# Local attention in one megakernel: new PSUM banks for every stage, row-split transposes, another step order

### What does this kernel compute?

```python
def _layer(x, wqkv, qs, ksc, wo, lg, lb, w1, b1, w2, b2):
    h = shift_token(x)                      # channels 64..127 come from the token before
    q, k, v = jnp.split(h @ wqkv, 3, axis=-1)
    ...                                     # to heads
    q = l2norm(q) * qs
    k = l2norm(k) * ksc
    q, k = rotary_xpos(q, k)
    o = local_attention(q, k, v)            # own window and the one before, causal, softmax
    x = x + o @ wo
    h = shift_token(x)
    h = (h - h.mean(-1)) / jnp.sqrt(h.var(-1) + 1e-05) * lg + lb
    a, g = jnp.split(h @ w1 + b1, 2, axis=-1)
    return x + (a * jax.nn.gelu(g)) @ w2 + b2
```

### What was edited?

It rewrites the last block's banks, buffers and step lists; what is computed stays.

- PSUM banks are given to each stage by tables; each of the four projections has its own bank (4, 6, 3, 5), and the four pairs' scores alternate between banks 0, 1 and 2, 3. `freed` waits for the last earlier reader of a bank.
- Keys and queries are turned in two groups per unit and probabilities in two, each of 16 transposes of 64 rows to 64 columns; rows 0 to 63 go to one bank and rows 64 to 127 to another.
- The shift products run for the shifted channels 64 to 127 only; the other channels are read from `xm` in SBUF, so statistics and normalisation take four halves in place of two tiles.
- Two `z_out` copies of 512 columns take the place of four of 256; there are four buffers of probabilities in place of two, and three `hT` in place of two.
- The step lists are new, n runs from -2 to 19, and a unit is spread over more steps: its feed-forward output comes in step m + 4 in place of m + 2. The end of the block (`finish`, `finish_apply`) is spread over steps 15 to 19.

```diff
+        QK_BANK = (4, 6, 3, 5)
+        V_BANK = (4, 5)
+        X_BANK = 1
+        TURN_QK = ((4, 2), (6, 7))
+        SCORES = ((0, 1), (2, 3), (0, 1), (2, 3))
+        TURN_P = ((7, 6), (1, 0))
+        Z_BANK = (7, 5)
+        OUT_BANK, SHIFT_BANK, NORMED_BANK, FFN_BANK = 5, 2, 4, 6
+        HIDDEN = ((1, 0), (3, 7))
...
+        def freed(eng, *uses):
+
+
+            for ready, count, m in uses:
+                if live(m):
+                    eng.wait_ge(ready, count)
+                    return
...
+            def turn_qk(m, half_):
...
+                for j in range(2):
+                    for b_ in range(2):
+                        for t in range(TB):
+                            for r in range(2):
+                                rows = slice(r * DH, (r + 1) * DH)
+                                o = (j * PAIRS1 + 2 * half_ + b_) * P
+                                c = (j * 2 + b_) * P + t * DH
+                                mm = pe.transpose(bank(TURN_QK[half_][r])[:, c:c + DH], qk[m % 2][t][rows, o:o + P],
+                                                  ident[rows, rows])
...
+            def turn_probs1(m, half_):
...
+                for a in range(2):
+                    for h in range(2):
+                        for t in range(TB):
+                            for r in range(2):
+                                rows = slice(r * DH, (r + 1) * DH)
+                                mm = pe.transpose(turned_probs(half_, r)[:, (a * 2 + h) * TB + t, :],
+                                                  p1[2 * half_ + a][rows, h, t, :], ident[rows, rows])
...
-                o = bank(6)[:, S:2 * S].rearrange("p (t d) -> p t d", t=TB)
-                pe.matmul(o[:, :, 0:64], ident[:], xm[s][:, :, 0:64], start=True, stop=True, skip_group_check=True)
-                pe.matmul(o[:, :, 64:P], shift[:], xm[s][:, :, 64:P], start=True, stop=False, skip_group_check=True)
...
+                o = shifted()
+                pe.matmul(o, shift[:], xm[m % 2][:, :, DH:P], start=True, stop=False, skip_group_check=True)
...
+            def mid_parts(m, t):
+
+                return xm[m % 2][:, t, 0:DH], shifted()[:, t, :]
...
+                for t in range(TB):
+                    for k, part in enumerate(mid_parts(m, t)):
+                        last = dve.tensor_scalar(hn[:, t, k * DH:(k + 1) * DH], part, mv[:, 0, t, 0:1], rstd[:, 0, t:t + 1],
+                                                 ALU.subtract, ALU.mult)
```

The step lists of the change for PE, DVE, ACT and POOL:

```diff
+                project1(n, 2)
+                turn_probs1(n - 2, 0)
+                turn_probs1(n - 2, 1)
+                turn_qk(n - 1, 0)
+                turn_qk(n - 1, 1)
+                turn_x(n + 1)
+                project1(n, 3)
+                scores1(n - 1, 1)
+                turn_normed(n - 3)
+                scores1(n - 1, 0)
+                ffn_out(n - 4)
+                project1(n + 1, 0)
+                values1(n - 2, 0)
+                scores1(n - 1, 3)
+                values1(n - 2, 1)
+                project1(n + 1, 1)
+                scores1(n - 1, 2)
+                attn_out(n - 2)
+                hidden(n - 3, 1)
+                shift_mid(n - 2)
+                project_v(n, 1)
+                hidden(n - 3, 0)
+                project_v(n - 1, 0)
...
+                normalise1(n - 2, 0)
+                normalise1(n - 2, 3)
+                residual_mid(n - 3)
+                rotate(n, 1)
+                stats_mid(n - 3)
+                normalise1(n - 2, 2)
+                gate(n - 4)
+                normed_mid(n - 3)
+                probs_out(n - 2, 0)
+                rotate(n, 2)
+                norm_floor(n, 1)
+                probs_out(n - 2, 1)
+                query_scales(n - 1)
+                neg_max(n - 1, 1)
+                neg_max(n - 1, 0)
+                rotate(n, 3)
...
+                residual_out(n - 4)
+                norm_floor(n, 0)
+                normalise1(n - 1, 1)
+                neg_max(n - 1, 3)
+                rotate(n + 1, 0)
+                neg_max(n - 1, 2)
...
+                expo(n - 1, 3)
+                square(n + 1, 1)
+                expo(n - 1, 2)
+                gelus(n - 3)
+                value_out(n - 1, 0)
+                value_out(n, 1)
+                square(n + 1, 2)
+                probs_out(n - 1, 0)
+                probs_out(n - 1, 1)
+                turned_out(n, 0)
+                shift_in(n + 2)
+                turned_out(n, 1)
+                normed_out(n - 2)
+                square(n + 1, 3)
+                expo(n, 1)
+                square(n + 2, 0)
+                expo(n, 0)
+                z_out(n - 1, 0)
+                z_out(n - 1, 1)
...
+                add_rot(n - 1, 2)
+                inverse_norm(n - 1, 1)
+                normalise1(n - 2, 1)
+                add_rot(n - 1, 3)
+                scale_keys(n - 1)
+                normalise1(n - 2, 3)
+                ln_rstd(n - 3)
+                add_rot(n, 0)
+                inverse_norm(n - 1, 0)
+                add_rot(n, 1)
+                window_values(n - 2)
+                copy_x(n + 2)
```

More of the change, by code:

```diff
@@ L372, in build_program @@
         nrq8 = two(from_scratch, TB, H1)
[L373 to L376 removed]
+        mx1, nb1, sm1, rs1 = ([from_scratch(2, TB) for _ in range(PAIRS1)] for _ in range(4))
         oT1 = two(from_scratch, PAIRS1, S)
@@ L436, in one, with run_steps @@
             return A[name].rearrange("(a d) -> a d", a=1)
-        def run_steps(eng, step, after=None):
-            for n in range(-3, UNITS + 2):
-                step(n, n % 2)
-                if after and n >= UNITS - 4:
-                    after(n - UNITS + 4)
+        def run_steps(step):
+            for n in range(-2, UNITS + 4):
+                step(n)
         out_sem = sem("out_sem")
@@ L1006, in turned_out, with value_out @@
+            def value_out(m, t):
+                if not live(m):
+                    return
+                act.wait_ge(f_vps[t], m + 1)
+                if later(m * 2 - 2):
+                    act.wait_ge(f_z, m * 2 - 2)
+                act.activation(v1[m % 2][:, t, :], bank(V_BANK[t]), ACT.Copy).then_inc(f_v[t], 1)
+            def turned_out(m, half_):
+                if not live(m):
+                    return
+                act.wait_ge(f_tr, m * 2 + half_ + 1)
                 if later(m * 4 - 4):
@@ L1574, in _ @@
+            run_steps(step)
         @block.vector
@@ L1937, in _ @@
             end_phase(dve, 3)
-            for s in range(2):
+            for s in range(3):
                 dve.memset(hT[s][64:P, 0:1], 0.0)
@@ L2014, in normed_mid @@
             def normed_mid(m):
+                if not live(m):
+                    return
                 dve.wait_ge(f_rstd, m + 1)
-                ln_apply(lambda t: hn[:, t, :], lambda t: bank(6)[:, S + t * P:S + (t + 1) * P],
-                         TB, 0).then_inc(f_hn, 1)
+                if later(m):
+                    dve.wait_ge(f_h2ps, m)
+                for t in range(TB):
+                    for k, part in enumerate(mid_parts(m, t)):
+                        last = dve.tensor_scalar(hn[:, t, k * DH:(k + 1) * DH], part, mv[:, 0, t, 0:1], rstd[:, 0, t:t + 1],
+                                                 ALU.subtract, ALU.mult)
```

573 lines of the change are left out of this document (278 added, 295 removed), and 2 rows, old and new, of the table UNITS.

### What did one profiled run look like?

How to read it: one execution, slowest core, us unless ns; L and a number is a source line. 1 busy time by engine, 2 the same in 40 slices (tenths; PEclk the granted TensorE clock), 3 DMA queues, 4 the chain that set the end, 5 groups by cost and what they waited for, 6 DMA issues and landing times. The chain is left out here.

```text
span 893.7 us, 22793 instructions
## 1 busy us (share of the span) xinstructions
PE 753.0 (84%) x7390; PEld 555.4 (62%) x7390; DVE 653.6 (73%) x1986; ACT 588.4 (66%) x1784; POOL 527.4 (59%) x603
## 2 busy tenths in 40 slices
PE   4989999999989736881664589999999999999784
PEld 3666766666668626881551256777777777766564
DVE  5778888888858654553675668888888888887555
ACT  2778888888841004660542468888888888877660
POOL 4744554554533872326843877777777777776411
PEclk9999999999999756995896899999999999999898
DMA  8554444444400382331100000000000000000001
GB/s 204 155 187 177 167 163 176 171 163 176 171 2 4 116 275 71 109 99 47 46 12 1 0 2 2 1 2 2 1 1 2 2 3 1 1 1 2 13 2 35
DMA packets 62016, 61.79 MB, mean 69 GB/s; under 512 B 13275, under 2 KB 50766, under 8 KB 61774
## 3 DMA queue, kind: packets, MB, share of 16 engines
q1 hardware_dynamic: 59854, 56.17, 19.1%
q0 software_dynamic: 2048, 4.20, 1.6%
HBM read 17.55 MB, written 23.00 MB: 45 GB/s over the span
## 5 line engine op out<-in xcount | busy, mean ns | idle before, releaser
L645 POOL TENSOR_TENSOR scratch<-scratch 128x256 f32<-128x256 f32 (+1 forms) x128 | 105.7, 826 | 111.9 <-DVE scratch L1634 111.8
L1022 ACT ACTIVATE scratch<-psum,scratch 128x128 f32<-128x128 f32 x256 | 113.8, 458 | 38.4 <-DVE scratch L1981 38.3
L877 ACT ACTIVATE scratch<-psum,scratch 128x256 f32<-128x256 f32 x256 | 117.5, 479 | 3.6 <-DVE scratch L1652 3.6
L773 POOL TENSOR_TENSOR big<-big 128x512 f32<-128x512 f32 x64 | 81.2, 1270 | 49.6 <-DVE big L1962 49.6
L782 POOL TENSOR_TENSOR scratch<-scratch,mhalf 128x16 f32<-128x16 f32 x32 | 93.0, 2905 | 16.4 <-DVE scratch L1968 16.4
L1953 DVE TENSOR_REDUCE scratch<-big 128x8 f32<-128x512 f32 x64 | 43.7, 682 | 43.3 <-ACT big L996 43.1
L1129 PE MATMUL psum<-scratch 128*64 128x256 f32 x480 | 62.1, 379 | 2.2 <-DMA scratch<-xT 2.2
L1645 DVE TENSOR_TENSOR psum<-psum,causal 128x512 f32<-128x512 f32 x64 | 44.7, 699 | 20.9 <-PE psum L1153 20.6
L1153 PE MATMUL psum<-scratch 64*128 64x128 f32 (+1 forms) x512 | 59.9, 353 | 0.0
L1179 PE MATMUL psum<-scratch 128*64 128x256 f32 (+1 forms) x512 | 56.1, 340 | 2.2 <-DVE scratch L1640 2.2
L877 ACT ACTIVATION_READ_ACCUMULATOR scratch<-psum,scratch 128x1 f32 x256 | 54.6, 213 | 0.0
(11 more groups left out here) (290 smaller groups left out, 2240.9 us busy)
## 6 DMA issues: line engine op xcount, KB each, us to landing
routed_in<-zfill SPq DMA_DIRECT2D x64, 256.0 KB, 2.3
scratch<-w_qkv SPq DMA_DIRECT2D x60, 193.0 KB, 2.2
scratch<-xT SPq DMA_DIRECT2D x60, 128.0 KB, 2.1
scratch<-routed_in SPq DMA_DIRECT2D x47, 64.0 KB, 1.8
routed_out<-scratch SPq DMA_DIRECT2D x23, 128.0 KB, 1.8
big<-in_L_ffn_W SPq DMA_DIRECT2D x1, 2048.0 KB, 8.6
stream<-in_L_attn_resid_pre SPq DMA_DIRECT2D x4, 256.0 KB, 4.5
big<-in_L_ffn_b SPq DMA_DIRECT2D x1, 1024.0 KB, 12.0
```

Source lines behind the costliest of these rows:

```text
L645: pool.tensor_tensor(y, y, rs[s][:, t, :].unsqueeze(2).to_broadcast([P, 2, n]), ALU.mult).then_inc(b_p, 1)
L773: pool.tensor_tensor(qk[s][t][:, j * INNER:(j + 1) * INNER], t1[i % 2], t2[i % 2], ALU.add).then_inc(f_add, 1)
L877: last = act.activation(pr[s][:, t, h, :], scores_of(s)[:, h, t * S:(t + 1) * S], ACT.Exp, bias=nb[s][:, 2 * t + h:2 * t + h + 1], accum_o ...
L1022: last = act.activation(p1[k][:, h, t, :], bank(h)[:, t * P:(t + 1) * P], ACT.Exp, bias=nb1[k][:, h, t:t + 1], scale=rq8[s][:, t, 2 * a + ...
```

### What were the times without the change?

| | us |
|---|---|
| median of three executions | 892.57 |
| lowest and highest | 889.56, 892.71 |
| the profiled execution's own time | 895.43 |
| its span, first to last instruction | 893.7 |
| the last block in it, from its first transpose to the end | 475.6 to 893.7 |

### Faster or slower?

Change in run time: -3.2%.

| | before | change |
|---|---|---|
| median, us | 891.07 | 861.93 |
| lowest and highest of 4 | 889.16, 892.71 | 861.41, 866.81 |
| ratio, 95% interval | | 0.9682 [0.9644, 0.9720] |
| span of the profiled execution, us | 893.7 | 865.1 |

A forecast was written before the change was run, and what follows sets the result against it. PE was taken to bound the steady steps, but not start or drain. Start -10.5, fill -5, steady -6 and drain -10 sum to -31.5 us off the 892.57 median: 861 us, range 843 to 887.

The forecast's parts named there:

- The steady step: Units 2 to 12: 21.6 us in place of 22.19, over PE's own 21.1; -6 us in ten steps.
- the price of a half-height turn: PE's transposes of keys, queries and probabilities: 48 ns each, 64 per step, 3.1 us.
- changes between kinds: PE switching between half-height and full products: 0.14 us each by a 0.58 us group of turns, 0.35 per step.
- The half us for DVE: Steady step: DVE's waits beside POOL put it half a us over PE's 21.1, at 21.6.
- rival B: Steady steps: DVE becomes the bound through sharing with POOL, one more 2.4 us collision per step; 874 us, 20%.
- The identity products: PE's steady step: dropping the products with the identity saves 0.42 us.
- The start: Block start to unit 0's attention output: first turn at 494, output at 523; -10.5 us.
- The fill: Units 0 to 2: feed-forward comes two steps later, so less PE work; -5 us of 44.7.
- The drain: Unit 12's output to the end: steps of 20.5, 19 and 18 and a tail of 26; 83.5 us, -10.
- C: Rival: start, fill and drain as long as before, only the steady -6 left; 886 us, 9%.
- E: Rival: half-height turns cost as much as full ones, 7.0 us in place of 3.1 per step; 910 us, 2%.
- D: Rival: ACT's queue holds PE up for exponentials each step, 3.9 us more at the lower clock; 912 us, 9%.

The follow-up runs named there:

- halves_in_sequence: In the changed kernel, all turns of rows 0 to 63 of a group first, then all of rows 64 to 127, instead of alternating; 863.50 us, 0.9700.
- full_turns: In the changed kernel, turns of keys, queries and probabilities at full height again, 32 in place of 64 per unit; 867.09 us, 0.9746.
- before_shift: In the kernel before, only shift products for channels 64 to 127, with statistics and normalisation in four halves; 894.37 us, 1.0018.
- all_no_drain: Changed kernel with row maxima in PSUM, identity products back, POOL's end inverse deviations one step later, no POOL drain in the block's steps; 840.57 us, 0.9405.
- max_and_identity: In the changed kernel, row maxima in PSUM plus the identity products and two-tile statistics and normalisation back; 852.10 us, 0.9548.
- max_in_psum: In the changed kernel, row maxima written to unused columns of a PSUM scores bank, so a tiny DVE product reads one operand there; 853.96 us, 0.9597.
- end_rstd_later: In the changed kernel, POOL's inverse deviations for the block's end moved one step later in its list; 859.13 us, 0.9614.
- max_end: In the changed kernel, row maxima in PSUM plus POOL's inverse deviations of the end one step later; 850.99 us, 0.9518.

### Why was the prediction right, point by point?

**The total** was right by terms that cancel, so its closeness is luck. Against the forecast the profiled block gained 13.0 in place of 6 (steady), 4.0 in place of 10.5 (start), 3.05 in place of 5 (fill) and 7.0 in place of 10 (drain and tail, 93.3 to 86.2); 27.1 together, of 31.5 forecast. The profiled span is 28.6 shorter since the block also began 1.55 earlier; the medians differ by 29.1.

**The steady step: direction and place right, size too small.** 20.9 in place of 21.6. The failing step is the price of a half-height turn: 48 ns was read from a row in which the halves do not alternate; alternating they cost 38 in the change (halves_in_sequence gives 47 when they do not). That is 0.64 us of the 0.88 by which PE's work came out lower (20.22 for 21.1). The other terms of PE's sum missed both ways. From one start to the next, mean of ten steps, projections, feed-forward output and its turned input cost 0.46 us more than before (3.73 to 3.94, 1.34 to 1.44, 0.22 to 0.37), for which the sum put 0.35 of changes between kinds; the products with the values cost 0.23 less (2.40 to 2.17) and the hidden layer 0.12 (2.89 to 2.77), which it put at nothing. Its sign for such a change, 0.58 us for a group of four turns, stands behind products with the values and not behind scores.

Of the Trainium skill's two rules on this, "TensorE: Matmul & The Clock Gate", § LDWEIGHTS (price by columns) would have 109 ns, and no run shows that: a load of 64 rows takes as long as one of 128 (medians 0.138 us in the change, 0.141 in full_turns), but the turns follow one another faster. "TensorEngine Tiling (Array Packing)", § Theoretical Speedup, has two at a time as its upper end, which by the 47 ns of one in sequence would be 47 for the pair; the traces show 76 (2 x 38) in the change and 67 where PE does not wait, so part of it.

**The half us for DVE was right, and rival B's mechanism with it.** DVE is busy 20.0 of 20.9, and waiting beside POOL costs one of its products 1.87 us a step (40 x (630 - 163) ns in ten steps). Taking that away shortens the step by 0.33, and start and fill by 1.7 and 2.7; with the identity products back as well, no wait of PE for DVE is named any more and the step is 0.57 shorter (20.33). That is the forecast's half us. The idle time that the profile names doesn't show it: of PE's 0.68 us a step 0.28 are for DVE and 0.38 for exponentials, and the wait for the residual is counted as busy. B had one more wait of 2.4 us in each step that PE could not hide; 1.87 were there, and the step shows 0.33 of them. The Trainium skill, "SBUF — State Buffer", § Who interferes with whom, has DVE instructions with two SBUF inputs wait; the trace agrees for sums, scalings and normalisations (0.163 with one input in PSUM, up to 1.26 with two). It does not for the power: a product with two SBUF inputs at 659.82 took 0.69 while POOL's L842 ran.

**The identity products were sized wrong.** -0.42 us was taken from PE's chain as if it went from the step. On PE 0.22 goes, since the next product then pays for being first; before_shift shows 0.06 in the step, and in the change they are worth less than nothing (step 20.89, with them 20.72), since PE waits there for DVE's four normalisations (L2134). A chain that names PE alone says neither what the next product will pay nor how near the next engine is. The sum did not have the standing of the turns in blocks as a term of its own (4.1 to 3.49 us, full_turns).

**The start failed at "first turn at 494"**, 18.4 us behind the first transpose: it came after 23.0. The queue ahead of the turn did shrink as forecast (PE was ready at 488.3), but POOL was late by the 5.42 us of its drain. That is 4.6 of the 6.5 us by which the term was too large; from the turn to the output it took 31.2 us for the forecast's 29. Without the stand the turn comes after 17.55. The start of all_no_drain, 46.78, is below 58.22 by the forecast's 10.5 and 1 us more; 4.5 of that came with the drains and 2.9 with the other edits (51.29 in max_and_identity).

What the prediction could not read off stands in the code. In the kernel before the block's first drain is not the one ahead of L788, which took 0.16: `copy_x` ends with a `pool.drain()` for the first unit alone, which the change leaves out. POOL's rows there:

```profile
475.05 0.39 POOL L764 COPY scratch<-stream 128x256 f32<-128x256 f32 x1 [1.63 <-DVEq L170]
482.01 1.26 POOL L773 TENSOR_TENSOR big<-big 128x512 f32<-128x512 f32 x1 [6.57 <-DVE big L1962]
```

POOL waits 6.57 us for a rotation behind that drain in any case, so a stand of 5.4 would have cost nothing there. In the change the first drain comes behind that wait, on the way to PE's first turn. That a drain at the old place would take the stand away from L835 is likely by this, and not tested.

**The fill** was sized too large by 2 us. PE's work did fall as the text says, by 6.7 us (43.4 to 36.7), but 3.7 of it became idle time: PE waits 4.3 us for DVE, which is busy 39.7 of 41.7. max_in_psum, which eases DVE, takes 2.7 more off.

**The drain failed at "steps of 20.5, 19 and 18"**: 19.74, 26.69, 17.36. The 23.95 it started from is a mean of 26.18, 26.19 and 19.48. Of the middle one's 7.7 us too many, POOL's wait for the finished tiles is 3.87 (end_rstd_later), and 6.4 with DVE eased as well (max_end). The text spread DVE's end work over five steps, and forgot that POOL's power for it stands in POOL's queue: a step that is moved takes its helper along, and everything behind that helper waits. The tail (22.45, forecast 26) gave 3.5 back.

**Rivals.** C and E are refuted by the table and by 38 ns. D exists at a tenth of its price: PE waits 0.38 us a step for exponentials at L1513 (3.8 in ten), at the full clock, where 3.9 had been put from the thinned-out end of the block. That is the place with next to no slack which the prediction had walked to (10.0 us against 10.2).

Open: why POOL's first drain in the block stands 5.4 us. No run tests what the new banks by themselves gave to the start, the fill and the drain; there the text goes by the rows.

### What carries over to other kernels?

An instruction's share of the chain isn't what goes when it is cut: the next one may pay part of it, and another engine may be right behind. Test an edit alone before its time goes into a sum. Look at short instructions whose mean is several times their least; they show contention, and moving one operand to another memory may cost one line. When a step is moved or a drain is left out, list what it leaves waiting in every queue, the helper engine's too.

### What did the runs show of the hardware?

- Two half-height transposes on different row halves, each half with its own PSUM bank, cost 76 ns the pair in turn in the change and 67 in max_and_identity, where PE does not wait between the blocks; 94 in sequence (halves_in_sequence), 109 as one at full height (full_turns).
- A 128x4 DVE product with both inputs in SBUF takes 0.163 us alone and up to 1.26 us beside a POOL sum, scaling or normalisation; with one input in PSUM it took 0.160 to 0.164 in all 64 cases (max_in_psum). Part of the waiting then moved to a 128x512 product (0.692 to 1.027 us).
- The first drain on POOL in the block stood 5.4 us in every profile of the change that has one, at either of two places (L835, L862); later ones 0.16. In the kernel before it lies inside a wait of 6.57 us, and its length can't be read.
